# One core, four layers: row extremes moved inside attention passes, reciprocals as exp(-ln x), router biases added by broadcast, split parts stored as whole rows

## The chip, the cores and the metric

The kernel runs on 1 core of a Trainium2 chip. The metric is the device time of one execution in microseconds (us); of several runs the median counts. The engines are PE (TensorE), DVE (VectorE), ACT (ScalarE), POOL (GpSimd) and SP (SyncE, which here only issues DMAs). Each runs its own instruction stream; they meet at semaphores.

## The reference

Four layers work one after the other on x of 2 x 2048 tokens, 128 wide (T = 4096 columns); each layer adds an attention part and a feed-forward part to x. Only these parts bear on the change:

- Layer 1: `keys_weight = exp(...); keys_weight / cumsum(keys_weight); cumsum(keys_weight * keys) * values`, and a router whose logits are `x @ router_w + router_b + load_balancer`, with top 2 of 4 and a softmax.
- Layer 2 (the third): 16 heads of 8 channels, causal. Heads 0 to 5 are softmax(q k / sqrt(8)), heads 6 to 9 are hyperbolic, with `1 / (eps + arccosh(...))` as the score, heads 10 to 15 use q and k divided by their norms. A weight of +-1, sign(W), multiplies x as the feed-forward part.
- Layer 3: an attention of 32 head pieces whose softmax runs over columns, and a dense attention of 8 heads over which a router picks 3.

## The kernel before, in words

The kernel is a sequence of stages. Each stage is a `Scope` with one `Block`: it starts when the one before has ended on all engines, and most stages end with a wait for their own DMAs. What a stage takes is therefore paid in full; within a stage the engines overlap. `Steps` makes an engine wait for its own last instruction.

x lies on chip as 128 channels x 4096 tokens. Where float32 accuracy is wanted from bf16 matmuls, a value is split into three bf16 parts and the products are stacked along the contraction.

The stages that the change touches, in the order in which they run:

1. `cumulative_attention` (L751). On DVE alone, for each batch of 2048 tokens: a running sum, `reciprocal` (L764), two multiplies, a second running sum, a multiply and an addition, each a step.
2. `route_softmax` (L772). For each of 32 tiles of 128 tokens PE computes the logits (L633) and then adds the two bias vectors, each as a matmul with one row of ones (L635). DVE copies the 128 x 128 logits (L794) and ranks them.
3. `head_inputs` (L949). 16 chunks of 512 columns (q, then k) go through a software pipeline over PE, ACT, DVE and POOL. In one round DVE rotates chunk k (three operations), clips k-1 (L1046, waits for ACT's square root L1007, `timed`), scales k-2 (`reciprocal` L1053 after ACT's second square root L1011, `rooted`) and splits k-3 and k-4.
4. `row_extremes` (L1152), called twice: for the 6 dot heads (`dot_max`, row maxima) and, after both passes, for the 4 hyperbolic heads (`hyp_min`, row minima). For each head and batch, and each of 16 row tiles, PE writes up to 2048 scores of the causal part to PSUM (512 to a matmul, the last one masked by a 128 x 128 matmul, L1192), and DVE reduces them in one instruction (L1203) into one of two slots. `store_rows` writes the dot maxima to DRAM, from where the dot pass loads them as extra contraction rows.
5. `causal_pass` (L1213), for the dot heads and then for the cosine heads; `hyperbolic` uses it too, with a `chain`. It takes two heads and both batches at a time, a pair; there are three pairs in the dot and in the cosine pass. A pair has 40 key/query steps (`STEPS`, 10 to a query chunk on average), each for two batches: n and n+1. In one step PE writes the scores of n+2 and n+3 into a ring of three PSUM slots (L1274; where the step is diagonal also the masks, L1278), ACT takes exp of 128 x 1024 scores (L1319), and PE adds up P times values, two head slots each for n and n+1 (L1289, float32, 32 output columns each). At the end of each of the four query chunks DVE copies the sums (L1331). q and k are loaded anew for a pair when the pair before has been summed.
6. The stage `divide` (L1392): one `reciprocal` of 128 x 4096, a multiply, and sign(W) on ACT.
7. `project_parts` (L2153). q and k of layer 3 are split into three bf16 parts each, and SP stores every part in 16 pieces (L2219): 48 DMAs for q and 48 for k, in a DRAM layout (part, channel, tile, group, token) in which 128 tokens lie together.
8. `column_softmax_sums` (L1580). For each of 32 head pieces SP loads 24 blocks of 8 rows x 2048 (L1635), two pieces ahead; a row is 4096 bytes together. PE, DVE (row maxima, L1756) and ACT work through 16 row tiles of each piece.

SP's queue is in order in all of these: a load stands behind the waits that were issued before it.

Of the kernel before, what the change touches and what calls it, by code (L numbers as in the profile page):

```python
# [148 lines left out]
def cols(tile, c, n=CH):  # L149
    return tile[:, bass.ts(c, n)]  # L150
# [476 lines left out]
def router_logits(pe, ps, src, w, n, biases=None, ones=None):  # L627


    for t in range(NT):  # L630
        out = ps[:, t * n:(t + 1) * n]
        last = not biases
        mm = pe.matmul(out, src[:, t * 128:(t + 1) * 128], w, start=True, stop=last)  # L633
        for k, b in enumerate(biases or []):
            mm = pe.matmul(out, ones, b, start=False, stop=(k == len(biases) - 1))  # L635
    return mm
# [114 lines left out]
def cumulative_attention(nc, x, e, keys, values, one):  # L751

    with Scope(nc, "cumulative") as sc:
        sums = sc.sb("sums", [128, T])
        own, weighted = sc.sem("dve_step"), sc.sem("weighted")
        with nc.Block() as block:
            @block.vector
            def _(dve):
                steps = Steps(dve, own)
                ones = one.to_broadcast([128, S])  # L760
                for b in range(B):
                    at = slice(b * S, (b + 1) * S)
                    steps(dve.tensor_tensor_scan(sums[:, at], ones, e[:, at], 0.0, ALU.mult, ALU.add))
                    steps(dve.reciprocal(sums[:, at], sums[:, at]))  # L764
                    steps(dve.tensor_tensor(e[:, at], e[:, at], sums[:, at], ALU.mult))
                    steps(dve.tensor_tensor(e[:, at], e[:, at], keys[:, at], ALU.mult))
# [5 lines left out]
def route_softmax(nc, src, router, biases, ones_row, tri, w):  # L772

    with Scope(nc, "route1") as sc:
# [3 lines left out]
        ps = sc.ps("ps", [128, NT * NE1])  # L778
        own, logits_ready, shifted, exped = sc.sem("dve_step"), sc.sem("logits_ready"), sc.sem("shifted"), sc.sem("exped")
        with nc.Block() as block:  # L780
            @block.tensor
            def _(pe):
                router_logits(pe, ps, src, router, NE1, biases, ones_row).then_inc(logits_ready, 1)
# [7 lines left out]
            def _(dve):  # L791
                steps = Steps(dve, own)
                dve.wait_ge(logits_ready, 1)
                steps(dve.tensor_copy(logit[:, :, :].rearrange("p t e -> p (t e)"), ps[:, :]))  # L794
# [154 lines left out]
def head_inputs(nc, xn, W, cos, sin, jobs):  # L949
# [5 lines left out]
    names = ("projected", "rotated", "squared", "summed", "timed", "clipped", "rooted", "scaled", "high", "rested", "mid",  # L955
             "low", "t_high", "t_rested", "t_mid", "t_low", "stored", "dve_step")
    with Scope(nc, "hi") as sc:
        (projected, rotated, squared, summed, timed, clipped, rooted, scaled, high, rested, mid, low, t_high, t_rested, t_mid,
# [17 lines left out]
        with nc.Block() as block:  # L976
# [19 lines left out]
            def _(act):  # L996
                def square(n):
# [145 lines left out]
def load_stacks(sp, q_dst, k_dst, qd, kd, head, b, sem, rows=HD, at=0):  # L1143
# [5 lines left out]
    return 2  # L1149


def row_extremes(nc, name, loads, rows, heads, m, op, mask, ident_b):  # L1152

# [1340 lines left out]
```

## Time and profile before

| | |
|---|---|
| median of 3 runs | 7710.29 us (7709.41 to 7713.49) |
| the profiled execution | 7716.94 us, its span 7715.2 us |
| mean granted TensorE clock | 0.818 of full speed |
| busy share of the span | PE 69%, DVE 68%, ACT 50%, POOL 19% |
| stretch of layer 2 from its row maxima to its row minima | 2335 to 3357 us |

A row of a timeline gives start and duration in us, engine, line, operation, output<-input, and in brackets how long the engine had been idle and who ended that. "x4" is a merged run of four. A row of a windows view gives, for a stretch, its length and each engine's busy time with the number of instructions, then the granted PE clock as a share of 2.4 GHz, the DMA share and GB/s. PE's float32 matmuls stand as two instructions each.

### The profile page before, as it was taken

Reading aid. Unit: us, or ns where it says so; the run is one execution under the profiler, and the core shown is the slowest. Engines: PE = TensorE matmul, PEld = TensorE weight load, DVE = VectorE, ACT = ScalarE, POOL = GpSimd, SP = SyncE. Lnnn points to the kernel's source line nnn. Section 1 sums busy time; section 2 is a strip of 40 time slices with the busy share of each in tenths; the row PEclk is TensorE's granted clock in tenths of the full one; section 3 lists DMA queues with packets and bytes.
Section 4 is the critical chain, followed back from the end, with each engine's and each line's share of the span. In section 5 each row is a group of like instructions: output and inputs, shape, how many; then the busy total and the mean of one; then the engine's idle time right before and its main releaser. Section 6 shows DMA issues by size and latency. Waiting matters only on the chain. (4 is left out here: it accounts for less than half of the span.)

```text
span 7715.2 us, 82833 instructions
## 1 busy us (share of the span) xinstructions
PE 5338.0 (69%) x23111; PEld 1825.7 (24%) x23111; DVE 5234.0 (68%) x5896; ACT 3855.8 (50%) x5302; POOL 1488.6 (19%) x695
## 2 busy tenths in 40 slices
PE   5466669959746777743233326666665799999999
PEld 2122234333211111100000101111112344444443
DVE  3688744453478400478888649999994388888887
ACT  4333222223430366349889539999993233333333
POOL 0244400000010000000000000000000177777776
PEclk7777789969865688655555669999998799999999
DMA  0000000000012111100000021110112211111110
GB/s 16 4 0 0 4 19 0 14 0 0 4 68 47 25 23 26 35 19 0 12 1 0 34 45 22 22 22 19 20 22 78 91 28 28 28 28 28 28 26 13
DMA packets 75941, 174.05 MB, mean 23 GB/s; under 512 B 38626, under 2 KB 46958, under 8 KB 67278
## 3 DMA queue, kind: packets, MB, share of 16 engines
q1 hardware_dynamic: 75614, 170.09, 9.3%
q8 instruction: 157, 2.57, 0.1%
q14 instruction: 170, 1.39, 0.1%
HBM read 118.80 MB, written 51.23 MB: 22 GB/s over the span
## 5 line engine op out<-in xcount | busy, mean ns | idle before, releaser
L1705 ACT ACTIVATE cs_E<-cs_s_ps,cs_neg 128x1024 f32<-128x1024 f32 x1024 | 1140.7, 1114 | 120.8 <-DVE cs_neg L1756 120.7
L1756 DVE TENSOR_REDUCE cs_neg<-cs_s_ps 128x1 f32<-128x1024 f32 x1024 | 1173.0, 1216 | 27.1 <-PE cs_s_ps L1667 17.3
L2024 ACT ACTIVATE da_P<-da_P 128x1024 f32<-128x1024 f32 x512 | 541.2, 1057 | 932.1 <-DVE da_P L2099 913.2
L2065 POOL TENSOR_TENSOR da_psum<-da_psum,da_P 128x1024 f32<-128x1024 f32 x384 | 905.5, 2358 | 365.4 <-ACT da_P L2024 331.5
L2082 DVE TENSOR_REDUCE da_mx<-da_s_ps 128x1 f32<-128x1024 f32 x512 | 623.9, 1220 | 198.5 <-PE da_s_ps L1948 198.4
L1667 PE MATMUL cs_s_ps<-cs_q,cs_k 64*128 64x512 bf16 x2048 | 405.6, 394 | 413.2 <-ACT cs_E L1705 394.0
L1289 PE MATMUL hypb_o_ps<-hypb_P,hypb_vq 128*32 128x512 f32 (+3 forms) x640 | 193.6, 933 | 607.6 <-DVEq L1503 404.3
L2099 DVE TENSOR_TENSOR da_P<-da_s_ps,da_lift 128x1024 f32<-128x1024 f32 x512 | 600.7, 1215 | 4.9 <-PE da_s_ps L1952 3.4
L2062 POOL TENSOR_TENSOR da_psum<-da_P 128x1024 f32<-128x1024 f32 x64 | 150.3, 2349 | 2346.7 <-ACT da_P L2024 2346.6
L1948 PE MATMUL da_s_ps<-da_k,da_q 64*128 64x512 f32 x2048 | 553.2, 618 | 22.5 <-DMA da_v<-vf 15.9
L1678 PE MATMUL cs_r_ps<-cs_E,cs_w 128*32 128x512 f32 x4096 | 549.1, 610 | 1.3 <-DVE cs_w L1739 1.3
L1962 PE MATMUL da_o_ps<-da_P,da_v 128*64 128x512 f32 x2048 | 495.9, 605 | 0.0
L1952 PE MATMUL da_s_ps<-da_q,da_k 64*128 64x512 f32 x2048 | 482.8, 590 | 0.0
L478 PE MATMUL scan_y_ps<-scan_hC,consts 128*128 128x512 f32 x512 | 347.5, 816 | 143.9 <-POOL scan_hC L514 142.0
L514 POOL TENSOR_TENSOR scan_hC<-scan_h,scan_c_sb 128x1024 f32<-128x1024 f32 x128 | 301.4, 2355 | 642.6 <-DVE scan_h L537 642.6
L1667 PEld LDWEIGHTS cs_s_ps<-cs_q,cs_k 64*128 64x128 bf16 x2048 | 98.2, 93 | 1003.2 <-ACT cs_E L1705 976.2
L500 ACT ACTIVATE scan_dA<-mamba_dts,mamba_wt 128x1024 f32 x128 | 147.1, 1150 | 341.5 <-DVE scan_h L537 332.7
L1203 DVE TENSOR_REDUCE dot_max_mt<-dot_max_ps 128x1 f32<-128x128 f32 (+3 forms) x192 | 236.0, 1285 | 55.7 <-PE dot_max_ps L1192 53.1
L1076 POOL TENSOR_TENSOR hi_t_rest<-hi_time,hi_t_parts 128x512 f32<-128x512 f32 x16 | 18.9, 1182 | 1319.5 <-ACT hi_t_parts L1016 1319.5
L1952 PEld LDWEIGHTS da_s_ps<-da_q,da_k 64*128 64x128 f32 x2048 | 197.8, 187 | 240.0 <-issue 225.6
L1319 ACT ACTIVATE cos_P<-cos_s_ps 128x1024 f32<-128x1024 f32 (+1 forms) x240 | 196.0, 937 | 87.8 <-PE cos_s_ps L1278 80.9
L1948 PEld LDWEIGHTS da_s_ps<-da_k,da_q 64*128 64x128 f32 x2048 | 175.7, 186 | 223.0 <-DVE da_mx L2082 123.9
(425 smaller groups left out, 8987.7 us busy)
## 6 DMA issues: line engine op xcount, KB each, us to landing
da_q<-qf SPq DMA_DIRECT2D x32, 512.0 KB, 7.0
da_k<-kf SPq DMA_DIRECT2D x32, 512.0 KB, 9.0
cs_q<-q_parts SPq DMA_DIRECT2D x384, 32.0 KB
cs_k<-k_parts SPq DMA_DIRECT2D x384, 32.0 KB
qf<-fp_out SPq DMA_DIRECT2D x4, 2048.0 KB, 6.3
kf<-fp_out SPq DMA_DIRECT2D x4, 2048.0 KB, 6.3
vf<-pv_V SPq DMA_DIRECT2D x32, 256.0 KB, 3.4
da_v<-vf SPq DMA_DIRECT2D x16, 512.0 KB, 11.4
```

The costliest lines, as they stand in the source:

```text
L478: mm = pe.matmul(y_ps[:, k, q * CH:(q + 1) * CH], ident, hC[:, k, q * CH:(q + 1) * CH], start=first, stop=last)
L1667: mm = pe.matmul(s_ps[:, seg.slot(u, RING, 2), c * CH:(c + 1) * CH], k[half, p, i * 128:(i + 1) * 128], q[half, p, at], start=True, stop=True)
L1678: mm = pe.matmul(r_ps[32 * a:32 * a + 32, t // ST % 2, :], weight, E[:, seg.slot(t, E_RING), a // 2, (a % 2) * CH:(a % 2 + 1) * CH], start ...
L1705: act.activation(E[:, seg.slot(t, E_RING), h, :], s_ps[:, seg.slot(u, RING, 2), :], ACT.Exp, bias=neg[:, g, j, h:h + 1], accum_out=z[:, g, ...
L1756: dve.tensor_reduce(neg[:, g, j, h:h + 1], s_ps[:, seg.slot(u, RING, 2), :], AX.X, ALU.max, negate=True).then_inc(maxed, 1)
L1948: mm = pe.matmul(s_ps[:, slot, c, :], q[half(c), p, tile * 128:(tile + 1) * 128], k[half(c), p, part * CH:(part + 1) * CH], start=True, st ...
L1952: mm = pe.matmul(s_ps[:, slot, c, :], k[half(c), p, kt * 128:(kt + 1) * 128], q[half(c), p, (quad % CPB) * CH:(quad % CPB + 1) * CH], star ...
L1962: mm = pe.matmul(o_ps[half(c), :], v[:, p, 2 * u + c, :], P[:, g % RING, c, :], start=(u == 0), stop=(u == UNITS - 1))
L2024: act.activation(P[:, g % RING, :, :], P[:, g % RING, :, :], ACT.Exp).then_inc(exped, 1)
L2065: pool.tensor_tensor(psum[:, :, :], psum[:, :, :], P[:, g % RING, :, :], ALU.add).then_inc(pooled, 1)
L2082: dve.tensor_reduce(mx[:, g // UNITS % 2, g % UNITS // 2, g % 2:g % 2 + 1], s_ps[:, slot, :, :].rearrange("p c n -> p (c n)"), AX.X, ALU.m ...
L2099: dve.tensor_tensor(P[:, g % RING, :, :], s_ps[:, slot, :, :], lift[:, quad % 2, :].unsqueeze(1).to_broadcast([128, 2, CH]), ALU.add).then ...
```

## The change

- `cumulative_attention`: both running sums first; ACT computes Ln and Exp (scale -1) of them in chunks of 512 while DVE goes on; the two multiplies change order.
- `route_softmax`: the two biases are spread once (two matmuls at the start) and added by DVE in two broadcast additions.
- `head_inputs`: both square roots become Ln and Exp (scale 0.5 and -0.5), so the reciprocal on DVE goes.
- `row_extremes` goes. A new `paired_pass` replaces `causal_pass` for the cosine heads (now first), with the dot heads' row maxima inside, and for the dot heads, with the hyperbolic heads' row minima inside: four units of at most 512 columns each in a step. It loads pairs and items two ahead.
- `divide`: Ln and Exp on ACT in place of the reciprocal, without a preload of a table set.
- Layer 3's parts lie in DRAM as (part, 128, T): three stores each of 128 rows of 8192 bytes, and the loads of `column_softmax_sums` gather 8 x 16 pieces of 128 tokens.

```diff
 def cumulative_attention(nc, x, e, keys, values, one):
...
+                for c in range(NC):
+                    if c % CPB == 0:
+                        act.wait_ge(summed, c // CPB + 1)
+                    steps(act.activation(cols(inv, c), cols(sums, c), ACT.Ln))
+                    act.activation(cols(inv, c), cols(inv, c), ACT.Exp, scale=-1.0).then_inc(inverted, 1)
...
+                for at in batches:
+                    dve.tensor_tensor_scan(sums[:, at], ones, e[:, at], 0.0, ALU.mult, ALU.add).then_inc(summed, 1)
+                steps(dve.tensor_tensor(e[:, 0:S], e[:, 0:S], keys[:, 0:S], ALU.mult))
...
 def route_softmax(nc, src, router, biases, ones_row, tri, w):
...
+                for k, b in enumerate(biases):
+                    mm = pe.matmul(b_ps[:, k, :], ones_row, b, start=True, stop=True)
+                mm.then_inc(biases_ready, 1)
+                router_logits(pe, ps, src, router, NE1).then_inc(logits_ready, 1)
...
+                for k in range(len(biases)):
+                    spread = b_sb[:, k, :].unsqueeze(1).to_broadcast([128, NT, NE1])
+                    steps(dve.tensor_tensor(logit[:, :, :], logit[:, :, :] if k else logits, spread, ALU.add))
...
 def head_inputs(nc, xn, W, cos, sin, jobs):
...
-                    act.activation(time[:, n % 4, :], n_ps[:, n % 2, :], ACT.Sqrt, bias=W["inv_c"]).then_inc(timed, 1)
+                    steps(act.activation(time[:, n % 4, :], n_ps[:, n % 2, :], ACT.Ln, bias=W["inv_c"]))
+                    act.activation(time[:, n % 4, :], time[:, n % 4, :], ACT.Exp, scale=0.5).then_inc(timed, 1)
...
-                    act.activation(f[:, n % 4, :], f[:, n % 4, :], ACT.Sqrt).then_inc(rooted, 1)
+                    steps(act.activation(f[:, n % 4, :], f[:, n % 4, :], ACT.Ln))
+                    act.activation(f[:, n % 4, :], f[:, n % 4, :], ACT.Exp, scale=-0.5).then_inc(rooted, 1)
...
-                    steps(dve.reciprocal(f[:, n % 4, :], f[:, n % 4, :]))
...
+def paired_pass(nc, name, loads, rows, pairs, head0, values, o_dram, z_dram, mask_b, ident_b, ext):
...
+    SP_RING, P_RING, M_RING, PER_N = 2, 4, 3, 2
+    chunks = [(i, o, min(CH, (i + 1) * 128 - o)) for i in range(ST) for o in range(0, (i + 1) * 128, CH)]
...
+                sp.wait_ge(cleared, 4)
+                get(0)
+                get_item(0)
+                get_item(1)
+                get(1)
...
+            @block.tensor
...
+                def extreme(u):
+                    x, (i, o, w) = u // len(chunks), chunks[u % len(chunks)]
+                    if u % len(chunks) == 0:
+                        pe.wait_ge(m_loaded[x % 2], (x // 2 + 1) * 16 * m_dma[0])
+                    if u >= M_RING:
+                        pe.wait_ge(reduced, u - M_RING + 1)
...
+                    mm = pe.matmul(m_ps[:, u % M_RING, 0:w], qm[half(u % 2), x % 2, i * 128:(i + 1) * 128],
+                                   km[half(u % 2), x % 2, o:o + w], start=True, stop=not diagonal)
+                    if diagonal:
+                        mm = pe.matmul(m_ps[:, u % M_RING, w - 128:w], ident_b, ext["mask"], start=False, stop=True)
...
+                    for n in range(0, nh, 2):
+                        if n + 2 < nh:
+                            score(hp, n + 2)
+                            score(hp, n + 3)
+                        for u in range(PER_N * n, min(PER_N * (n + 2), n_units[hp])):
+                            extreme(first_unit[hp] + u)
+                        weigh(hp, n)
+                        weigh(hp, n + 1)
...
+            @block.vector
...
+                for tile in (q[:, :, :, :], k[:, :, :, :], qm[:, :, :], km[:, :, :]):
+                    dve.memset(tile, 0.0).then_inc(cleared, 1)
...
+                def extreme(u):
...
+                    dve.wait_ge(m_scored, u + 1)
+                    dve.tensor_reduce(mu[:, x % 2, i, o // CH:o // CH + 1], m_ps[:, u % M_RING, 0:w], AX.X, ext["op"]).then_inc(reduced, 1)
+                    if u % len(chunks) == len(chunks) - 1:
...
+                        dve.wait_ge(reduced, u + 1)
+                        dve.tensor_reduce(ext["m"][:, at:at + ST], mu[:, x % 2, :, :], AX.X, ext["op"]).then_inc(kept, 1)
...
-        row_extremes(nc, "dot_max", dot_loads, 48, N_DOT, m, ALU.max, masks["neg_qk"], ident_b)
-        store_rows(nc, "dot_m", m[:, :], B * N_DOT * ST, m_dot, ident_b, True)
...
+        paired_pass(nc, "cos", cos_loads, 48, (HEADS - N_DOT - N_HYP) // 2, N_DOT + N_HYP, values, o_dram, z_dram, masks["neg_kq"], ident_b,
+                    dict(items=[pairs_of(hp) for hp in range(N_DOT // 2)], loads=dot_loads, rows=48, heads=N_DOT, m=m, op=ALU.max,
+                         mask=masks["neg_qk"], none=-3e38))
+        store_rows(nc, "dot_rows", m[:, :], B * N_DOT * ST, m_dot, ident_b, True)
...
+        paired_pass(nc, "dot", dot_b_loads, 51, N_DOT // 2, 0, values, o_dram, z_dram, masks["neg_kq"], ident_b,
+                    dict(items=[pairs_of(0), pairs_of(1), []], loads=hyp_loads, rows=54, heads=N_HYP, m=m_least, op=ALU.min,
+                         mask=masks["big_qk"], none=3e38))
...
-            small(nc, "divide", [("dve", lambda e: e.reciprocal(z[:, :], z[:, :])),
+            small(nc, "divide", [("act", lambda e: e.activation(z[:, :], z[:, :], ACT.Ln)),
+                                 ("act", lambda e: e.activation(z[:, :], z[:, :], ACT.Exp, scale=-1.0)),
...
-                                sp.dma_start(dst[at, p, :], src[stack[slot], :, bass.ds(head, 1), :].rearrange("x e n -> x (e n)"))\
-                                  .then_inc(loaded[p], 16)
+                                sp.dma_start(dst[at, p, :].rearrange("x (c e t) -> x c e t", c=16, e=1),
+                                             src[stack[slot], :, :, bass.ds(head, 1), :]).then_inc(loaded[p], 16)
...
-            (W["W" + n], 1.0, W["b" + n], [(q, g, dram[q, :, :, c, :]) for q in range(3) for c, g in enumerate(groups)])
+            (W["W" + n], 1.0, W["b" + n], [(q, slice(0, 128), dram[q, :, :]) for q in range(3)])
```

## Rows read from the trace of the kernel before

**Rows 1.** Timeline, start of `cumulative_attention`, DVE.

```profile
1615.02 4.42 DVE L763 TENSOR_TENSOR_SCAN cumulative_sums<-consts,l1a_e 128x2048 f32<-128x2048 f32 x1 [25.15 <-PEq L227]
1619.48 12.95 DVE L764 RECIPROCAL cumulative_sums<-cumulative_sums 128x2048 f32<-128x2048 f32 x1
1632.47 2.29 DVE L765 TENSOR_TENSOR l1a_e<-l1a_e,cumulative_sums 128x2048 f32<-128x2048 f32 x1
```

**Rows 2.** Timeline, Ln and Exp of one chunk of 512 in layer 3's norm.

```profile
4410.06 0.67 ACT L184 ACTIVATE ln_rstd<-ln_ps,consts  x1
4410.85 0.63 ACT L186 ACTIVATE ln_rstd<-ln_rstd  x1
```

**Rows 3.** Timeline, the two routers' logits: layer 0's on PE, layer 1's copy.

```profile
1094.44 13.84 PE L633 MATMUL route_ps<-moe_wt,xn 128*128 128x32 f32 x64 [13.48 <-PEq L141]
...
1724.40 0.29 DVE L794 COPY route_logit<-route_ps 128x128 f32<-128x128 f32 x1 [47.12 <-PE route_ps L635]
```

**Rows 4.** Timeline, one round of `head_inputs` in the q half, DVE.

```profile
2188.09 0.69 DVE L1046 TENSOR_SCALAR hi_f<-hi_n_ps 128x512 f32<-128x512 f32 x1 [1.27 <-ACT hi_time L1007]
2188.70 0.48 DVE L1051 TENSOR_SCALAR hi_time<-hi_time,l2w_wt 128x512 f32<-128x512 f32 x1
2189.21 3.35 DVE L1053 RECIPROCAL hi_f<-hi_f 128x512 f32<-128x512 f32 x1
```

**Rows 5.** Timeline: the reciprocal of `divide`, and a table load in `hyp_m`.

```profile
4336.52 25.75 DVE L1392 RECIPROCAL l2o_z<-l2o_z 128x4096 f32<-128x4096 f32 x1 [20.74 <-PEq L141]
...
3357.33 1.28 ACT L1417 ACT_TABLE_LOAD   x1
```

**Rows 6.** The page, parts 5 and 6: Exp of 1024 columns on chip; 2 MB stores.

```profile
L2024 ACT ACTIVATE da_P<-da_P 128x1024 f32<-128x1024 f32 x512 | 541.2, 1057 | 932.1 <-DVE da_P L2099 913.2
...
qf<-fp_out SPq DMA_DIRECT2D x4, 2048.0 KB, 6.3
```

**Rows 7.** Timeline, end of `project_parts`: last split, k's stores, next stage.

```profile
4439.31 1.89 DVE L2196 TENSOR_TENSOR l3p_parts<-l3p_rest,l3p_parts 128x512 bf16<-128x512 f32 x3
...
4478.82 47.67 SPq L2219 DMA_DIRECT2D k_parts<-l3p_parts  x48
4529.95 0.50 PEld L237 LDWEIGHTS l3v_ps<-xn,l3w_wt 128*128 128x128 f32 x2 [95.25 <-issue]
```

**Rows 8.** Timeline: start of `column_softmax_sums`, and layer 3's load of small pieces.

```profile
4543.08 1.76 DVE L1716 MEMSET cs_k<- 128x2048 uint32 x1 [0.38 <-issue]
...
4558.45 1.46 PE L1667 MATMUL cs_s_ps<-cs_q,cs_k 64*128 64x512 bf16 x6 [19.18 <-DMA cs_k<-k_parts]
...
5849.94 27.83 SPq L145 DMA_DIRECT2D l3a_r<-r  x16
5888.30 4.42 DVE L1801 TENSOR_TENSOR l3a_a<-l3a_a,l3a_r 128x4096 f32<-128x4096 f32 x1 [41.58 <-PEq L141]
```

**Rows 9.** Windows: row maxima, dot pass, cosine pass, row minima, column softmax.

```profile
2335.00:2597.00 262.00, 182.48 (x672) 42.39 (x672) 238.03 (x204) 0.00 (x0) 0.00 (x0) 0.50 0.19 36
2606.50:2894.00 287.50, 218.03 (x1632) 57.82 (x1632) 8.30 (x12) 199.57 (x243) 4.05 (x8) 0.87 0.12 23
2894.00:3177.00 283.00, 221.22 (x1632) 57.77 (x1632) 8.31 (x12) 196.04 (x240) 3.99 (x7) 0.86 0.12 23
3177.00:3357.00 180.00, 121.60 (x448) 28.25 (x448) 159.03 (x137) 0.00 (x0) 0.00 (x0) 0.50 0.19 40
4600.00:5000.00 400.00, 277.83 (x1932) 56.07 (x1932) 389.69 (x454) 369.41 (x663) 0.00 (x0) 1.00 0.11 21
```

**Rows 10.** Timeline, PE in the cosine pass: a plain step, then a diagonal one.

```profile
2968.53 0.61 PE L1274 MATMUL cos_s_ps<-cos_q,cos_k 48*128 48x512 bf16 x4
2969.07 1.36 PE L1289 MATMUL cos_o_ps<-cos_P,cos_vq 128*32 128x512 f32 x8
...
2972.20 0.39 PE L1274 MATMUL cos_s_ps<-cos_q,cos_k 48*128 48x512 bf16 x2
...
2973.28 1.06 PE L1289 MATMUL cos_o_ps<-cos_P,cos_vq 128*32 128x512 f32 x8
```

**Rows 11.** Groups by shape, DVE, row maxima: widest single chunk and narrowest.

```profile
L1203 DVE TENSOR_REDUCE dot_max_mt<-dot_max_ps 128x1 f32<-128x512 f32 x12 | 8.3, 692 | 2.4 <-PE dot_max_ps L1192 2.4
...
L1203 DVE TENSOR_REDUCE dot_max_mt<-dot_max_ps 128x1 f32<-128x128 f32 x12 | 3.5, 291 | 46.3 <-PE dot_max_ps L1192 44.9 <-DVE l_m L1205 1.4
```

**Rows 12.** Timeline, first matmul of the cosine pass.

```profile
2905.53 0.61 PE L1274 MATMUL cos_s_ps<-cos_q,cos_k 48*128 48x512 bf16 x2 [20.65 <-DMA cos_k<-k_stack]
```

More of the change, by code:

```diff
@@ L622, in build, with router_logits @@
             store(nc, [(io["out"].rearrange("(t p) d -> p t d", p=128), acc[:, :, :])])
-def router_logits(pe, ps, src, w, n, biases=None, ones=None):
+def router_logits(pe, ps, src, w, n):
     for t in range(NT):
[L631 to L635, printed above, removed]
+        mm = pe.matmul(ps[:, t * n:(t + 1) * n], src[:, t * 128:(t + 1) * 128], w, start=True, stop=True)
     return mm
@@ L753, in cumulative_attention, with _ @@
     with Scope(nc, "cumulative") as sc:
-        sums = sc.sb("sums", [128, T])
-        own, weighted = sc.sem("dve_step"), sc.sem("weighted")
+        sums, inv = sc.sb("sums", [128, T]), sc.sb("inv", [128, T])
+        own, weighted, act_steps = sc.sem("dve_step"), sc.sem("weighted"), sc.sem("act_step")
+        summed, inverted = sc.sem("summed"), sc.sem("inverted")
         with nc.Block() as block:
+            @block.scalar
+            def _(act):
+                steps = Steps(act, act_steps)
+                act.preload_act_table_set("natural_log_exp_and_others")
+                for c in range(NC):
[3 more added lines that the diff above has]
+                    act.activation(cols(inv, c), cols(inv, c), ACT.Exp, scale=-1.0).then_inc(inverted, 1)
             @block.vector
@@ L760, in _ @@
                 ones = one.to_broadcast([128, S])
[L761 to L766, printed above, removed]
+                batches = [slice(b * S, (b + 1) * S) for b in range(B)]
+                for at in batches:
+                    dve.tensor_tensor_scan(sums[:, at], ones, e[:, at], 0.0, ALU.mult, ALU.add).then_inc(summed, 1)
+                steps(dve.tensor_tensor(e[:, 0:S], e[:, 0:S], keys[:, 0:S], ALU.mult))
+                for b, at in enumerate(batches):
+                    if b:
+                        dve.wait_ge(summed, b + 1)
+                        steps(dve.tensor_tensor(e[:, at], e[:, at], keys[:, at], ALU.mult))
+                    dve.wait_ge(inverted, CPB * (b + 1))
+                    steps(dve.tensor_tensor(e[:, at], e[:, at], inv[:, at], ALU.mult))
                     steps(dve.tensor_tensor_scan(sums[:, at], ones, e[:, at], 0.0, ALU.mult, ALU.add))
@@ L996, in _ @@
             def _(act):
+                act.preload_act_table_set("natural_log_exp_and_others")
+                steps = Steps(act, act_step)
                 def square(n):
@@ L1395, in causal_attention, with hyperbolic @@
             linear(nc, "proj_o", [dict(terms=[(W["Wo"], y), (W["bin"], xn)], dst=x, by="dve", bias=W["proj_b"], add=x)])
-def hyperbolic(nc, C, W, qd, kd, qtd, ktd, m_hyp, values, o_dram, z_dram, io, ident_b, masks):
+def hyperbolic(nc, C, W, loads, m, m_hyp, values, o_dram, z_dram, io, ident_b, masks):
     least = float(np.float32(1.0 + 1e-7))
     rows = 54
-    def loads(sp, q, k, head, b, sem):
-        return (load_stacks(sp, q, k, qd, kd, head + N_DOT, b, sem) +
-                load_stacks(sp, q, k, qtd, ktd, head, b, sem, rows=1, at=48))
     with Scope(nc, "hyp") as sc:
-        m = sc.sb("m", [128, B * N_HYP * ST])
         t = sc.sb("t", [128, B * N_HYP * ST])
-        row_extremes(nc, "hyp_min", loads, rows, N_HYP, m, ALU.min, masks["big_qk"], ident_b)
         per_head = m[:, :].rearrange("p (b h i) -> p h b i", b=B, h=N_HYP)
```

203 lines of the change are left out of this document (138 added, 65 removed).

## The prediction

> **What bounds the kernel now.** The page's 40 slices come first: no engine is full throughout, each stretch has its own limit. Since stages follow one another, I read each changed stage by its timeline, and layer 2's middle by the windows view. The reader should see four patterns. In `cumulative_attention` and `divide` DVE works alone, and reciprocals are most of it [rows 1, 5]. In layer 1's router DVE waits 47.1 us for PE [rows 3]. In `project_parts` the last split ends at 4441.2 and the next stage starts at 4530.0; between them SP issues stores, 48 in 47.7 us [rows 7]. In layer 2's middle, row maxima and minima keep DVE 88 to 91% busy and ACT not at all, the two passes keep ACT 69% and DVE 3% busy [rows 9]: two complementary halves, end to end, 2335 to 3357 us, 1022 us.
>
> **The small parts.** The sum is made against the profiled execution, 7716.9 us, which lies 6.6 above the median of 7710.3; the difference carries over to the median.
>
> *Running sums.* Two reciprocals of 12.95 us go: -25.9 [rows 1]. ACT needs 0.79 + 0.63 = 1.42 us for Ln and Exp of 512 columns [rows 2], 5.7 for a batch; beside it DVE has the second running sum (4.4) and a multiply (2.3). Without that cover 5.7 would be paid once.
>
> *Router.* The same loop without biases takes 13.8 us for 32 outputs a tile, also on a PE that had been idle [rows 3]. The difference to 47.1 over 32 tiles makes 1.04 us for a tile's two bias matmuls; once remains, and one more addition like the copy (0.3). 47.1 - 13.8 - 1.0 - 0.3: -32.0.
>
> *Head inputs.* A round is bound by DVE; 3.35 us go [rows 4]. But Sqrt (0.67, as the Ln) becomes Ln and Exp (1.42): the wait of 1.27 before the clip grows by 0.75. Next is the second pair: ready 1.42 after the first, when DVE has done the clip (0.69) and, for q only, the product (0.48), so it waits 0.3 or 0.8; I take 0.5. 16 x (3.35 - 0.75 - 0.5): -34, between -29 and -43.
>
> *Divide.* 25.75 us go [rows 5]. 1024 columns on chip take 1.06 [rows 6], 512 take 0.63 [rows 2]; so 4096 take 1.06 + 6 x 0.43 = 3.6, twice. Without a preload Ln and Exp each had a table load of 1.28 in `hyp_m`, of which one stands [rows 5]. 25.75 - 7.2 - 2.6: -15.9.
>
> *Stores of layer 3.* Six stores of 1 MB. 2 MB landed in 6.3 us [rows 6], so k's 3 MB take 9.4; q's go beside the projection of k. Leaving the stage is bounded by 0 and by today's 3.5 from the last issue to the next stage [rows 7]; I take 3.5, as all of that remains. 88.8 - 9.4 - 3.5: -75.9.
>
> *Loads of the column softmax.* A load has 128 pieces of 256 bytes in place of 8 of 4096. The nearest row: 16 loads of 256 pieces of 512 bytes took 38.4 us, 1.2 for 128 pieces [rows 8]. 24 loads then take 28.8 where 13.6 passed from the memset to the first matmul: +15, at least 0. Later heads' loads are two ahead and hide behind 40.4 us a head ((5849.9 - 4558.4) / 32 [rows 8]).
>
> Together **-168.7**.
>
> **The passes.** One step of `paired_pass`: PE writes scores (S), four extreme units, then weighs (W); DVE reduces the units. Three slots: a step's last unit waits for the reduction of its first, and the next step's first unit stands on PE behind this last unit, W and S. With full-width units DVE has then three left, 3 x 0.69 [rows 11], less than PE's way round, so the chain sets the period:
> - last unit. Four score matmuls take 0.54, so 0.27 a pair of row halves; a diagonal step 1.08 [rows 10], so a mask adds 0.14 with its change of array shape. Eight of ten last units are masked, and they are a quarter narrower: 0.33;
> - W 1.0 and S 0.54 [rows 10]; on the diagonal, by columns, 0.63 and 0.88; mean 1.53;
> - first unit 0.39 to its end [rows 10] and 0.05 to start DVE (the gap between steps in rows 1);
> - its reduction 0.69, mean over widths 0.64 [rows 11], and 0.05 back.
>
> Sum 2.99, so 3.0: 120 us for 40 steps. A pair adds four copies of the sums behind the reductions (0.69 each, width as in rows 11), four item ends (a small reduction with two waits, 0.4), and two exps (1.06) at the change of pair: **127 us**. ACT needs 65 [rows 9], so it is covered. Bounds: DVE alone, 24 x 0.69 + 4 x (0.69 + 0.56 + 0.43 + 0.29) = 24.5 an item (interpolated between rows 11), 98 a pair, 102 with copies and item ends; above, see the third rival.
>
> What encloses the pairs: SP's first load waits for four memsets, 24576 bf16 columns at 1.76 us for 4096 [rows 8], 11 us; then 11.5 to the first matmul (2905.5, from 2894.0) [rows 12]; the first item's loads stand behind the pair's eight, 0 to half of 11.5, I take 4; PE at half clock at first, 4. 30.5 together, 3 more in the dot pass with its extra loads. The end takes 9.1 (20.65 - 11.5 [rows 12]). SP's loads of item x+2 wait for item x and have a quarter of a pair; no pair reloads at its start any more. The dot pass's third pair has no items: between ACT's 65 and today's 87.5 with its reload ((283 - 11.5 - 9.1) / 3), I take 75.
>
> Cosine 30.5 + 381 + 9 = 420.5; dot 33.5 + 254 + 75 + 9 = 371.5; `store_rows` stays, 9.5 (2597 to 2606.5). 801.5 against 1022 [rows 9]: **-220.5**. In all -389: 7328 for the profiled execution, **7321** for the median.
>
> **Rivals.**
> 1. *DVE is the bound* (102 a pair): if PE gets ahead, the three slots never empty. Five pairs less 25 each: 7196. For it: PE lays scores and sums over one another [rows 10]. Against: the last unit's wait is written into the ring.
> 2. *PE keeps the half clock in both passes.* Both extremes stages ran at 0.50 throughout, with PE busy 68 to 70% and waiting for DVE [rows 9], as here. At most 2.25 us of the period double; fill does not (a score pair took 0.61 at half clock [rows 12], 0.39 at full), so +2.0 a step, 400 for 200 steps, 30 for the free pair: 7751, **slower**. It decides from a period of 4.95 us (389 / 200 more). Against: the column softmax ran at 1.00 with PE 69% busy and DVE the bound [rows 9], and the passes are at 0.86 despite idle loads. The Trainium skill, "TensorE: Matmul & The Clock Gate" (Part 1), has the clock follow PE's recent busyness, which leaves both open.
> 3. *Changes of array shape cost the whole fill*, 0.39 less 0.21 of streaming (512 columns at 2.4 GHz) = 0.18. A step has 5.2 (two for W, two for each of 1.6 masks); 0.13 more each makes 3.7 a step: 7461. Against: a mask cost 0.14 in all [rows 10]. The Trainium skill, "TensorEngine Tiling (Array Packing)" (Key Properties), says that a change of tiling mode drains the engine; that rule speaks for this rival, and the trace's diagonal step only in part.
> 4. *The small loads fill a head.* At twice the price of rows 8, 24 loads take 57.6, 17.2 above a head, for 31 heads: 7854, slower from 53 us (40.4 + 389 / 31). Against: even stores of 256 pieces went out at 1.0 us each [rows 7]. The Trainium skill, "DMA: Bandwidth & Descriptors" (Specifications), puts line rate at 512 bytes and more and names read-modify-write below; no row shows such loads.
>
> **Numbers.** My chain 0.56 (own range 7270 to 7390, a period of 2.8 to 3.3), DVE 0.17, shapes 0.14, half clock 0.08, loads 0.05. Low end: DVE's case, 7190. High end: the shapes' case, 7470; left out are the last two and the tails. A measurement tells some 0.2% (15 us) from none: faster 0.87 (the first three), slower 0.11 (most of the last two), same 0.02.
>
> **What would show it.** Right: in the cosine pass DVE reductions of 512 columns at 0.69 with short gaps ended by PE, a first unit every 3.0 us, PE clock near 1.0, 127 us a pair; no wait for loads in the column softmax after its first head; about 13 us from the last split to the next stage; rounds of `head_inputs` near 8 us. Wrong: gaps on PE ended by DMA in the column softmax, 0.5 as clock in the passes, or reductions back to back.

## The result, and the profile after

The changed kernel takes 7341.8 us (median of 4 runs, 7330.2 to 7346.3) against 7711.0 before (4 runs, 7709.4 to 7713.5): a ratio of 0.952, 95% interval 0.950 to 0.954. The forecast was 7321 within 7190 to 7470. The profiled execution took 7330.2, its span 7328.4; against the profiled execution of before (7716.9) that is -386.8, where the steps of the forecast add up to -389. So stage by stage, between the same landmarks of the two timelines:

| stretch | before | after | change | forecast |
|---|---|---|---|---|
| running sums and router, to the next stage's first matmul | 122.0 | 64.1 | -57.9 | -57.9 |
| head inputs, to the next stage's first matmul | 189.7 | 176.0 | **-13.7** | -34 |
| extremes and passes of layer 2 | 1021.9 | 792.8 | -229.1 | -220.5 |
| `hyp_m` and its rows | 13.7 | 8.8 | -4.9 | 0 |
| `divide`, from its loads on | 44.4 | 25.9 | -18.5 | -15.9 |
| layer 3's parts and their stores | 113.9 | 34.2 | -79.7 | -75.9 |
| column softmax | 1309.0 | 1324.4 | +15.4 | +15 |
| all else | | | +1.6 | 0 |

Two of these say more than their sums: the head inputs won less than half of what was forecast, and the column softmax comes to the forecast by another way than the forecast's. That the steps add up to the forecast is in part luck: what the head inputs missed, 20 us, the passes, `hyp_m`, `divide` and the stores won beyond theirs (8.6, 4.9, 2.6 and 3.8).

Timeline of the running sums and the router, DVE, ACT and PE (columns as in the rows of before): the reciprocals of [rows 1] are gone, ACT's Ln and Exp of 512 columns take 1.2 us together, and both lie beside DVE's second scan. The logits without biases take 13.81 us where DVE waited 47.12 [rows 3]; one broadcast addition takes 0.29.

```profile
1615.13 8.74 DVE L770 TENSOR_TENSOR_SCAN cumulative_sums<-consts,l1a_e 128x2048 f32<-128x2048 f32 x2 [25.15 <-PEq L227]
1619.59 0.63 ACT L761 ACTIVATE cumulative_inv<-cumulative_sums 128x512 f32<-128x512 f32 x1 [3.22 <-DVE cumulative_sums L770]
1620.25 0.63 ACT L762 ACTIVATE cumulative_inv<-cumulative_inv 128x512 f32<-128x512 f32 x1
...
1652.37 13.81 PE L631 MATMUL route_ps<-l_wt,xn 128*128 128x4 f32 x64
...
1666.29 0.29 DVE L815 TENSOR_TENSOR route_logit<-route_ps,route_b_sb 128x128 f32<-128x128 f32 x1 [13.65 <-PE route_ps L631]
```

Timeline of a round of the head inputs, DVE and POOL, answering to [rows 4]. The wait before the clip has grown from 1.27 to 1.93, the second pair of Ln and Exp costs 0.17, and DVE's two splits (L1086, L1090) take 1.64 each. Before, each took 0.68 to 0.69, but for the last chunk's two, which had no reciprocal beside them (1.63 and 1.64).

```profile
2115.06 0.69 DVE L1072 TENSOR_SCALAR hi_f<-hi_n_ps 128x512 f32<-128x512 f32 x1 [1.93 <-ACT hi_time L1032]
...
2116.32 0.55 DVE L1079 TENSOR_SCALAR hi_f<-hi_f,l2w_wt 128x512 f32<-128x512 f32 x1 [0.17 <-ACT hi_f L1037]
...
2117.51 1.64 DVE L1086 TENSOR_TENSOR hi_rest<-hi_a,hi_parts 128x512 f32<-128x512 f32 x1
2119.07 1.64 DVE L1090 TENSOR_TENSOR hi_parts<-hi_rest,hi_parts 128x512 bf16<-128x512 f32 x1
...
2117.33 1.28 POOL L1101 TENSOR_TENSOR hi_t_rest<-hi_time,hi_t_parts 128x512 f32<-128x512 f32 x1 [6.80 <-ACT hi_t_parts L1042]
2118.57 1.60 POOL L1105 TENSOR_TENSOR hi_t_parts<-hi_t_rest,hi_t_parts 128x512 bf16<-128x512 f32 x1
```

Timeline of POOL in a round of before: its two subtractions lay inside the reciprocal, which ran from 2178.90 to 2182.25.

```profile
2179.38 1.16 POOL L1076 TENSOR_TENSOR hi_t_rest<-hi_time,hi_t_parts 128x512 f32<-128x512 f32 x1 [8.04 <-ACT hi_t_parts L1016]
2180.49 1.16 POOL L1080 TENSOR_TENSOR hi_t_parts<-hi_t_rest,hi_t_parts 128x512 bf16<-128x512 f32 x1
```

Windows of the whole cosine and dot passes, answering to the first four of [rows 9]: 282.6 and 194.5 us of DVE and 203.6 and 201.8 us of ACT now lie in the same stretches, at a mean clock of 0.91 and 0.94.

```profile
2263.10:2686.00 422.90, 339.67 (x2304) 101.41 (x2304) 282.55 (x510) 203.64 (x240) 5.66 (x7) 0.91 0.19 38
2694.40:3055.90 361.50, 283.72 (x2080) 84.36 (x2080) 194.52 (x346) 201.81 (x241) 5.69 (x7) 0.94 0.19 39
```

Windows of two pairs, each from the last copy of the pair before to its own: the cosine pass's third, which begins at half clock (0.76 over its first 16.6 us), and the dot pass's second, at full clock throughout.

```profile
2550.30:2677.70 127.40, 108.58 (x762) 33.04 (x760) 90.45 (x168) 67.33 (x80) 0.00 (x0) 0.97 0.10 21
2851.60:2976.00 124.40, 106.75 (x770) 33.25 (x768) 90.42 (x168) 67.65 (x81) 0.00 (x0) 1.00 0.17 37
```

Timeline of PE in the cosine pass, from one step's last unit to that of the next: PE waits 0.57 us for DVE's reduction (L1458) ahead of these fourth units (0 to 0.62 over the steps of a pair), and for no other unit of a step.

```profile
2344.55 0.28 PE L1417 MATMUL cos_m_ps<-cos_km,cos_qm 64*128 64x256 bf16 x1 [0.57 <-DVE cos_mu L1458]
2344.77 0.23 PE L1420 MATMUL cos_m_ps<-l2w_masks,ident_b 128*128 128x128 bf16 x1
2344.93 1.06 PE L1405 MATMUL cos_o_ps<-cos_P,cos_vq 128*32 128x512 f32 x8
2345.92 0.61 PE L1391 MATMUL cos_s_ps<-cos_q,cos_k 64*128 64x512 bf16 x4
...
2347.53 0.33 PE L1417 MATMUL cos_m_ps<-cos_km,cos_qm 64*128 64x384 bf16 x1 [0.57 <-DVE cos_mu L1458]
```

Timeline of `hyp_m`, of `divide` and of the end of layer 3's parts. ACT changes from the first row's L1559 to L1560 with no table load between them, where before 1.28 stood [rows 5]; the next load (L1671) comes after `hyp_m`, and `divide` has none either. After the last splits three stores and 9.6 us of waiting are left of the 88.8 of [rows 7].

```profile
3055.86 0.31 ACT L1559 ACTIVATE hyp_t<-l_m_least 128x128 f32<-128x128 f32 x1 [8.51 <-DVE l_m_least L1558]
3056.20 0.40 ACT L1560 ACTIVATE hyp_t<-hyp_t,consts 128x128 f32<-128x128 f32 x1
...
3064.87 1.28 ACT L1671 ACT_TABLE_LOAD   x1 [5.47 <-PEq L1131]
...
4029.49 3.62 ACT L1541 ACTIVATE l2o_z<-l2o_z 128x4096 f32<-128x4096 f32 x1 [22.37 <-PEq L141]
4033.14 3.62 ACT L1542 ACTIVATE l2o_z<-l2o_z 128x4096 f32<-128x4096 f32 x1
...
4112.69 1.90 DVE L2338 TENSOR_TENSOR l3p_parts<-l3p_rest,l3p_parts 128x512 bf16<-128x512 f32 x3
4114.62 1.76 SPq L2359 DMA_DIRECT2D k_parts<-l3p_parts  x3
4124.24 2.07 PE L237 MATMUL l3v_ps<-xn,l3w_wt 128*128 x2 [15.31 <-PEq L2306]
```

Timeline of the column softmax: its first matmul, and DVE at a turn of the loop. PE, DVE and ACT run 2 heads and then a loop of 6 heads five times; DVE waits 3.95 us at the loop's head and again 1.47 one instruction later.

```profile
4156.66 1.46 PE L1810 MATMUL cs_s_ps<-cs_q,cs_k 64*128 64x512 bf16 x6 [23.29 <-DMA cs_k<-k_parts]
...
4473.00 0.17 DVE L1871 TENSOR_TENSOR cs_gap<-cs_low,cs_neg 128x16 f32<-128x16 f32 x1
4477.13 1.22 DVE L1899 TENSOR_REDUCE cs_neg<-cs_s_ps 128x1 f32<-128x1024 f32 x1 [3.95 <-issue]
4479.82 2.36 DVE L1899 TENSOR_REDUCE cs_neg<-cs_s_ps 128x1 f32<-128x1024 f32 x2 [1.47 <-issue]
```

From one head's copy of its sums to the next one's it is 39.5 to 39.9 us, before and after (the last aside), but the four heads with a turn take 42.5 to 43.4 before and 45.1 to 46.1 after. Before, DVE waited once at each turn, 2.85 to 3.50 us; after, it waits 3.22 to 4.02 and then 1.20 to 2.09.

### The profile page after: what moved, and what is told of

Read it like the earlier page. It is cut to its first block and busy times, and to the rows that moved or that the text cites. A ratio compares the mean times of both kernels' runs of the same rounds, so it can differ in the third digit from the quotient of the medians.

```text
span 7328.4 us, 80755 instructions
## 1 busy us (share of the span) xinstructions
PE 5187.8 (71%) x22987; PEld 1792.4 (24%) x22987; DVE 5223.5 (71%) x6369; ACT 3898.5 (53%) x5346; POOL 1499.8 (20%) x695
## 5 line engine op out<-in xcount | busy, mean ns | idle before, releaser
L2090 PE MATMUL da_s_ps<-da_k,da_q 64*128 64x512 f32 x2048 | 553.4, 618 | 22.8 <-DMA da_v<-vf 15.4
L1458 DVE TENSOR_REDUCE cos_mu<-cos_m_ps 128x1 f32<-128x512 f32 (+1 forms) x480 | 262.2, 604 | 129.4 <-PE cos_m_ps L1417 87.9
L1446 ACT ACTIVATE cos_P<-cos_s_ps 128x1024 f32<-128x1024 f32 (+1 forms) x240 | 203.6, 893 | 205.6 <-PE cos_s_ps L1395 117.2
L1446 ACT ACTIVATE dot_P<-dot_s_ps 128x1024 f32<-128x1024 f32 (+1 forms) x240 | 201.8, 894 | 173.5 <-PE dot_s_ps L1395 117.3
## 6 DMA issues: line engine op xcount, KB each, us to landing
da_k<-kf SPq DMA_DIRECT2D x32, 512.0 KB, 10.6
```

The lines of the kernel that those rows point to most:

```text
L1446: act.activation(P[:, n % P_RING, :, lo:CH], s_ps[:, n % SP_RING, :, lo:CH], ACT.Exp).then_inc(exped, 1)
L2090: mm = pe.matmul(s_ps[:, slot, c, :], q[half(c), p, tile * 128:(tile + 1) * 128], k[half(c), p, part * CH:(part + 1) * CH], start=True, st ...
```

## Experiments

Each alters the changed kernel. Times are medians, against its 7341.8.

### The head inputs

**POOL put off.** POOL starts on the splits of the time part when DVE has rotated the next chunk:

```diff
 pool.wait_ge(t_high, n + 1)
+pool.wait_ge(rotated, min(n + 5, total))
...
 pool.wait_ge(t_mid, n + 1)
+pool.wait_ge(rotated, min(n + 6, total))
```

> The changed kernel, but POOL starts its two subtractions of a round of the head inputs only when DVE has ended the next round's rotation, so that they fall into DVE's wait for ACT (1.93 us) instead of beside DVE's own two splits; DVE's and ACT's instructions and waits stay. Theory (DVE's splits, two operands from on-chip memory, take 1.64 us instead of 0.69 because POOL works on two such operands at the same time): the splits come back to 0.69, a round falls from 9.64 to about 7.75 us, the stage loses 16 x 1.9 = 30 us, and the program stands near 7300. Rival 1 (the splits are slow because ACT now writes and reads the same parts at that moment): ACT still does so, splits stay near 1.6, time unchanged. Rival 2 (POOL, put off, becomes late itself): DVE waits for POOL or for ACT behind POOL, rounds stay at 9.6 or more.

Measured: 7313.7 (7306.4 to 7331.1). Timeline of POOL and DVE in a round: POOL works in DVE's wait, at 1.15 us, and DVE's splits are back at 0.69.

```profile
2121.92 1.15 POOL L1102 TENSOR_TENSOR hi_t_rest<-hi_time,hi_t_parts 128x512 f32<-128x512 f32 x1 [5.45 <-DVE hi_a L1065]
...
2126.15 0.69 DVE L1086 TENSOR_TENSOR hi_rest<-hi_a,hi_parts 128x512 f32<-128x512 f32 x1
2126.76 0.69 DVE L1090 TENSOR_TENSOR hi_parts<-hi_rest,hi_parts 128x512 bf16<-128x512 f32 x1
```

A round takes 7.71 us (clip to clip) instead of 9.64, as the theory has it. The stage's stretch shrinks from 176.0 to 153.9, by 22 and not 30: 23 of DVE's 32 splits fall by 0.96 us each. Three were quick before, and in the last rounds no rotation is left to put POOL into, so that six stay at 1.64. ACT's copies lie where they lay, which rules out the first rival.

**DVE does POOL's part.** The two subtractions move from POOL's stream into DVE's, behind its own.

```diff
 dve.tensor_tensor(rest[:, n % 4, :], a[:, n % 4, :], part(parts, n, 0), ALU.subtract).then_inc(rested, 1)
+dve.wait_ge(t_high, n + 1)
...
+dve.tensor_tensor(t_rest[:, n % 4, :], time[:, n % 4, :], part(t_parts, n, 0), ALU.subtract).then_inc(t_rested, 1)
```

> The changed kernel, but DVE does POOL's two subtractions of a round of the head inputs as well, right after its own; POOL has nothing to do there. Theory (working beside POOL costs DVE 1.92 us a round): DVE's splits take 0.69 again, four instead of two, so a round falls by 1.92 and grows by 2 x 0.6: 8.9 us against 9.64, 10 us less in the stage although DVE has more to do. Rival (the two splits are slow for another cause, and what the shifted POOL of the other run won was the shift): splits stay at 1.6, a round is about 12, 40 us more.

Measured: 7334.8 (7325.6 to 7338.0). The timeline of DVE has four splits of 0.68 to 0.69 and a round of 8.92 (clip at 2109.86, the next at 2118.78); the stretch takes 165.4, 10.6 less, as expected; the medians, 7.0 apart, have overlapping runs, so the stretch decides. DVE alone is faster at four subtractions than at two with POOL helping.

### The passes

**Weighs apart.** PE's order in a step becomes scores, two units, one batch's weigh, two units, the other's.

```diff
-for u in range(PER_N * n, min(PER_N * (n + 2), n_units[hp])):
-    extreme(first_unit[hp] + u)
-weigh(hp, n)
-weigh(hp, n + 1)
+for m in (n, n + 1):
+    for u in range(PER_N * m, min(PER_N * (m + 1), n_units[hp])):
+        extreme(first_unit[hp] + u)
+    weigh(hp, m)
```

> The changed kernel, but PE's order within a step of the two passes is scores, two extreme units, weigh n, two units, weigh n+1, in place of four units and then both weighs. Theory (the period of 3.0 us is the chain: last unit, both weighs, scores, first unit, its reduction): the chain is cut in two, DVE's reductions (some 24.5 us an item, 102 us a pair with copies and item ends) become the bound, a pair falls from 127 us to between 102 and 115, and five pairs give 60 to 125 us: 7220 to 7280. Rival 1 (each change of array shape costs 0.13 us or more beyond what I counted): a step has two changes more, so at least 0.26 us of the gain of 0.3 to 0.6 a step goes, and it stands above 7290. Rival 2 (DVE bound already): nothing changes.

Measured: 7389.3 (7381.3 to 7404.0), 47 slower. No theory of mine foresaw it. The timeline of PE shows why:

```profile
2344.52 0.38 PE L1417 MATMUL cos_m_ps<-cos_km,cos_qm 64*128 64x512 bf16 x2
...
2344.98 1.05 PE L1405 MATMUL cos_o_ps<-cos_P,cos_vq 128*32 128x512 f32 x4
2345.97 0.39 PE L1417 MATMUL cos_m_ps<-cos_km,cos_qm 64*128 64x512 bf16 x2
2346.29 1.05 PE L1405 MATMUL cos_o_ps<-cos_P,cos_vq 128*32 128x512 f32 x4
```

One batch's two weighing matmuls (x4, as each stands as two instructions) take 1.05 us, as long as the four of both batches (x8) did in one go. n and n+1 write to different quarters of PE's columns and run beside one another; put apart, each pays the whole time. That the wait for DVE is gone (PE waits for none in these rows) is lost against 1 us more per step.

**Scores in the middle.** The weighs stay together, the scores go between the pairs of units.

```diff
+units = range(PER_N * n, min(PER_N * (n + 2), n_units[hp]))
+for u in units[:2]:
+    extreme(first_unit[hp] + u)
 if n + 2 < nh:
     score(hp, n + 2)
     score(hp, n + 3)
-for u in range(PER_N * n, min(PER_N * (n + 2), n_units[hp])):
+for u in units[2:]:
     extreme(first_unit[hp] + u)
```

> The changed kernel, but PE's order within a step of the two passes is two extreme units, the next step's scores, two units, and both weighs together. The run that put the weighs apart showed four weighing matmuls of one batch taking 1.05 us, as long as the eight of both batches, so weighs n and n+1 run beside one another in PE's four column quarters and must stay together. Theory (the period of 3.0 us is the chain last unit, weighs, scores, first unit, reduction): with the scores between the pairs of units the chain no longer holds weighs and scores in one piece; DVE's 102 us a pair is next, a pair falls from 127.4 to between 104 and 116, five pairs give 57 to 117 us, so 7225 to 7285 in median. Rival 1 (PE's own sum is the bound, about 2.5 us a step and more by the diagonals): 116 to 127 a pair. Rival 2 (exp, which now gets its scores later, becomes what the weighs wait for): PE waits for ACT ahead of the weighs and the pair stays at 127 or grows.

Measured: 7238.4 (7236.2 to 7239.1). Timeline of PE, and a window of one pair's length in the cosine pass, from the first copy of the sums in the second pair to that in the third:

```profile
2341.91 0.39 PE L1417 MATMUL cos_m_ps<-cos_km,cos_qm 64*128 64x512 bf16 x2
2342.14 0.60 PE L1391 MATMUL cos_s_ps<-cos_q,cos_k 64*128 64x512 bf16 x4
2342.57 0.74 PE L1417 MATMUL cos_m_ps<-cos_km,cos_qm 64*128 64x512 bf16 x2
...
2343.40 1.06 PE L1405 MATMUL cos_o_ps<-cos_P,cos_vq 128*32 128x512 f32 x8
```

```profile
2417.10:2523.50 106.40, 102.80 (x770) 32.56 (x768) 90.63 (x169) 67.62 (x81) 0.00 (x0) 1.00 0.20 42
```

At full clock a pair falls from 124.4 to 106.4 with the same instructions, so the chain did set the period. Five pairs make 90 of the 96 us that the passes lost; the rest goes with the clock, which in this execution stayed at full in every pair but the first of each pass. What binds next is not quite what the theory said: PE is busy for 102.8 of 106.4 us, DVE for 90.6. The size fits the chain, the next bound is the first rival's.

**Fourth unit last.** Scores, three units, both weighs, one unit.

```diff
-for u in range(PER_N * n, min(PER_N * (n + 2), n_units[hp])):
+for u in units[:3]:
     extreme(first_unit[hp] + u)
 weigh(hp, n)
 weigh(hp, n + 1)
+for u in units[3:]:
+    extreme(first_unit[hp] + u)
```

> The changed kernel, but the fourth unit of a step comes after both weighs: scores, three units, both weighs, one unit. Theory (chain): the wait of 0.57 us of PE for the first unit's reduction lies ahead of the fourth unit, and the weighs now fill it; DVE bound, a pair between 104 and 116, 7225 to 7285 in median. Rival (each unit that stands alone after weighs adds a change of array shape that costs as much as the wait): a pair stays near 127. If only the order of scores mattered, this run would not gain where the one with the scores in the middle does.

Measured: 7269.6 (7258.1 to 7272.7), a pair 115.1. Filling the wait ahead of the fourth unit with the weighs also wins, at the upper end of what was expected. Part of the distance to the run before is clock: this pair ran at 0.58 over its first 18.4 us, where the other's took 11.3 at full clock.

### The column softmax

**Loads later.**

```diff
-wait(sp, scored, (it * 2 + (p + 1)) * (2 * ST), sp_waits)
+wait(sp, scored, (it * 2 + (p + 1)) * (2 * ST) + 8, sp_waits)
```

> The changed kernel, but the column softmax's loads for head n+2 start four row tiles (some 10 us) later than the end of head n's scores, so that they no longer coincide with the turn of the engines' loop, which comes every six heads at just that point. Theory (the four heads with a turn take 5.9 us more than the others, 3.2 before the change, because the engines fetch the loop's instructions beside 24 loads of small pieces): those heads fall to at most the 3.2 of before, some 11 us in all, 7330 or a little under it in median. Rival (the loads as such make the heads longer, wherever they lie): the 2.7 us a turn stay or move to another head. If loads of 18 us started 10 us later landed too late, PE would wait for them in each head.

Measured: 7339.9 (7334.5 to 7342.7), a difference that these runs can't tell from none. The heads with a turn fall to 43.7 to 44.0, not to the 43 of before; that is two thirds of the theory's gain in them, and nothing moved to other heads. DVE's first wait at a turn is back at 2.79 to 2.99. The stage's heads took 7.7 us less, the first head's loads 2.6 more, and the dot pass of this execution 8.3 more than in the first profile.

**The old loads and stores.** Layer 3's DRAM layout, stores and loads as before the change (three places, as in the diff of the change, reversed).

> The changed kernel, but layer 3's parts are stored and loaded as before the change (48 stores a job, loads of rows of 4096 bytes). Theory (the small loads lengthen the loop's turns, and the first head's loads): the projection of the parts is 80 us longer again, the four heads with a turn come back from 45 to 46 us to about 42.5 to 43.5, the first matmul comes 4 us sooner, the last heads are unchanged: +64, 7406 in median. Rival (the turns grew because the code lies elsewhere, or by chance): the turns stay at 45 to 46 us, 7417 or more.

Measured: 7412.2 (7406.7 to 7424.2). The parts take 111.9, the first matmul comes at 17.3 us into the stage instead of 21.6, and the heads with a turn take 44.1 to 44.4: between the theory's 43 and the rival's 45. The timeline of DVE at a turn tells the two waits apart:

```profile
4562.42 1.23 DVE L1899 TENSOR_REDUCE cs_neg<-cs_s_ps 128x1 f32<-128x1024 f32 x1 [2.97 <-PE cs_s_ps L1810]
4564.98 2.36 DVE L1899 TENSOR_REDUCE cs_neg<-cs_s_ps 128x1 f32<-128x1024 f32 x2 [1.33 <-PE cs_s_ps L1810]
```

Over the four turns the first wait is 2.81 to 2.97, no longer than before the change, and the second, 1.33 to 1.58, has stayed. So the small pieces lengthen the first wait, which is about half of what the turns grew by.

**The loop moved.** DVE counts up a semaphore of no use 24 times ahead of its loop.

```diff
+for _ in range(24):
+    dve.sem_inc(pad, 1)
 steps = Steps(dve, own)
```

> The changed kernel, but ahead of the column softmax DVE increments a semaphore that nobody waits for 24 times, which only moves the place of its loop in its instruction stream. In the changed kernel and with the old loads DVE waits twice at a turn, at the loop's head (2.7 to 3.9 us) and again one instruction later (1.2 to 1.5 us); before the change it waited once (2.8 to 3.4). Theory (instructions come in blocks, and a block now ends just behind the loop's head, so two fetches follow one another): with the head moved the second wait goes, and the four heads with a turn fall from 45 to 46 us to about 44. Rival (the second wait comes from PE's or ACT's own fetch): DVE still waits a second time and the heads stay at 45 to 46.

Measured: 7338.7 (7329.4 to 7356.7). Timeline of DVE at the same turn: one wait, and then three reductions in a row.

```profile
4492.20 0.17 DVE L1874 TENSOR_TENSOR cs_gap<-cs_low,cs_neg 128x16 f32<-128x16 f32 x1
4496.63 3.49 DVE L1902 TENSOR_REDUCE cs_neg<-cs_s_ps 128x1 f32<-128x1024 f32 x3 [4.25 <-issue]
```

The second wait is gone at all four turns, the first is 3.54 to 4.34, and the four heads take 43.4 to 44.2. So the second wait, about the other half of the longer turns, depends on the place of DVE's loop in its instruction stream, which lies elsewhere in the changed kernel than before. No run had both the old loads and the moved loop. The median is unchanged within its spread: in this execution the first head's loads took 3.3 us more than in the first profile, and the passes some 9.

**The loop written out.** `FIRST, LOOP = 2, 30` in place of `2, 6`.

> The changed kernel, but the column softmax's loop of six heads is written out: one pass of 30 heads, so no turn of the loop lies between heads. Theory (the longer heads, 45.1 to 46.1 us against 39.5, pay for the turn): all heads take 39.5 to 39.8, 24 us less, 7318 in median. Rival (the fetch of the instructions is slowed by the loads whether or not there is a turn): the waits spread over more heads, and less than half of the 24 us is won.

Measured: 7310.9 (7306.3 to 7323.4). No head has a turn, and all but the last take 39.3 to 39.6; the stage falls by 30 us, more than the turns' 24, since the heads inside lose 0.2 each too.

### Together, and once more

> The changed kernel with three edits of the runs before together: POOL's subtractions in the head inputs put off into DVE's wait (-22 us in that stage's window), scores between the two pairs of units in the passes (-96 us in their windows), and the column softmax's loop written out (-30 us). The stages follow one another, so if each gain belongs to its own stage the three add up: -148 against a median of 7341.8, 7194. If one of them lives on another's waiting (a clock that falls in the next stage, loads that crowd elsewhere), it stands above 7210.

Measured: **7180.9** (5 runs, 7169.8 to 7186.7), a ratio to before of 0.931 (0.930 to 0.932). POOL put off, scores in the middle and the loop written out take 161 us from the changed kernel's median. Of the 149 between the two profiled executions the windows of the three stages make 21.9, 92.7 and 30.0, so the gains add up. The median came 13 below the 7194 expected; 12 of these lie between the changed kernel's profiled execution, the fastest of its runs, and its median.

> The changed kernel once more, unaltered, beside the others on one chip, to see what one and the same program varies by: its first runs gave 7330 to 7346. If the variation lies in how long PE is at half clock at the start of a pair (a pair took 124 to 137 us with the same instructions), the stages other than the two passes and the column softmax stay within 2 us and these make up the difference.

Measured: 7340.7 (5 runs, 7338.4 to 7358.1). The expectation holds in part. Of its profiled execution's 10 us over the first profile, the passes make 3.7 and the column softmax's start 2.5, but 2.6 lie between layer 1's router and the head inputs, more than the 2 I had allowed, and the column softmax won 2.2 back after its start. The windows of the cosine pass's second pair, first and second query chunk, show the same instructions at two clocks, 47.4 us in the first profile and 39.8 in this one:

```profile
2416.00:2434.50 18.50, 17.13 (x87) 4.80 (x89) 8.82 (x17) 6.72 (x10) 0.00 (x0) 0.56 0.80 153
2434.50:2463.40 28.90, 26.34 (x161) 7.23 (x158) 18.30 (x35) 13.05 (x16) 0.00 (x0) 0.81 0.13 28
```

```profile
2427.10:2440.70 13.60, 11.51 (x91) 4.34 (x91) 8.77 (x18) 6.82 (x11) 0.00 (x0) 1.00 1.05 172
2440.70:2466.90 26.20, 22.67 (x159) 6.87 (x157) 18.12 (x35) 12.89 (x16) 0.00 (x0) 0.93 0.20 49
```

## Why the prediction was right, and where it was not

*The passes: right, by its own chain.* Between the fourth units at 2344.55 and 2347.53 lie 0.38 for the unit and its mask, 0.99 and 0.44 for weighs and scores, 0.42 for the first unit to DVE's start, 0.69 and 0.06 for its reduction and the way back: 2.98, forecast 2.99. A pair at full clock throughout takes 124.4, one that starts at half clock 127.4 and more; the forecast was 127. Cutting the chain wins 18 us a pair. The third rival falls because the period fits without a surcharge for changes of shape, the first because DVE was busy for 282.6 of 422.9 us, the second by clocks of 0.91 and 0.94. What the forecast had too dear: the pair itself, by 2.6; waiting for the first item's loads (0.3 us in the cosine pass and 1.9 in the dot pass instead of 4); and the free pair (72.5 instead of 75).

*Head inputs: the failing step.* The step "3.35 us go, the wait of 1.27 grows by 0.75, the second pair waits 0.3 or 0.8" came near in each number (the wait grew by 0.66, the second pair waits 0.17 in the q half and 0.49 in the k half). Its error was to take the other DVE instructions of the round as fixed. The reciprocal had been the cover of POOL's two subtractions; with it gone they fall on DVE's two splits, which then take 1.92 us more a round. The rows say how: a split begun at 2117.51 ends at 2119.15, 0.54 after POOL's first instruction, and the next at 2120.71, 0.54 after POOL's second, so each ends about one split after POOL has let go (0.61 from one start to the next where POOL is away). It holds the other way round too: POOL's second subtraction begins at 2118.57, while DVE's first split is not done, and takes 1.60 instead of 1.16. The Trainium skill, "SBUF — State Buffer" (Who interferes with whom), has this rule: DVE and GpSimd share one pair of ports as an exclusive lock; a DVE instruction with two inputs from SBUF contends with a GpSimd instruction that reads there, and one with at most one such input, outside the two-port performance modes, does not. The trace agrees, in the splits, and in the reciprocal, which ran beside POOL at its 3.35. With POOL put off the stage falls by 35.8 against before (189.7 to 153.9), forecast 34: the rest of the step came out.

*Column softmax: right sum, wrong reason.* The forecast charged +15 to the first head's loads, at 1.2 us a load. They took 17.7 us from the first issue to the first matmul, 0.74 a load: +4.1. The other 11 came at the loop's four turns, which the prediction did not look at, though their waits stood in the trace of before. About half is shown to come with the small pieces (DVE's first wait) and half with the code's place (its second). Why a turn costs a wait at all is argued, not shown. The Trainium skill, "Advanced Engine Details and Errata" (ISA Cache), says that the instruction cache of an engine (TensorE's is larger) has only two lines of 256 instructions each. The trace counts 95 instructions of DVE's stream in a head, 570 in a loop of six; that such a loop has to be fetched anew at each turn fits that, and so does the loop written out, but no row here shows the fetches themselves.

*`hyp_m` and `divide`.* The forecast left two table loads of 1.28 in `divide` and did not touch `hyp_m`. ACT loads a table set at 2076.0, at the start of the head inputs, and none again until 3064.9, behind `hyp_m`: four loads of 1.28 go there, 5.1 in all, which is its -4.9. `divide` has none, which is the 2.6 between -18.5 and -15.9. The Trainium skill, "ScalarE: Activation LUTs" (Table sets: the hidden batching unit), says that Ln and Exp share a set; these rows agree.

*The stores* were sized right; 9.6 us were left behind the last split, where 9.4 were counted for the stores; of the 3.5 kept for leaving the stage little remained. Running sums and router fit to the tenth in their sum (-26.3 and -31.7, forecast -25.9 and -32.0).

*Profile against median.* The steps matched the pair of profiled executions; the medians differ by 369, 20 less than the 389 forecast for them. The one of before was the longest shown, the one after the shortest. In eight profiles with unaltered passes the dot pass alone took 361 to 374 us, with the half clock at the start of a pair as in the windows above. In place of the forecast's 4 us a pass, half clock cost some 4 to 11 at the first pair (130.5 to 137.8 from its first scores, where a later pair at full clock takes 126.3), and a later pair can have it too. Why the same stream sometimes starts at half clock stays open.

## What to carry to other kernels

When an instruction is taken from an engine, ask what used to run beside it: here an operation of POOL that was free next to a one-input instruction was paid for next to one with two inputs. When a ring and an in-order engine form a chain, write the period down, and then look for other ready work to put into the chain's wait; here the order of the same instructions was worth 100 us. Work that PE runs beside other work, here two batches in different columns, must be issued together, or it is paid twice.

## What the hardware showed that was not expected

- Weighing matmuls on two of four column quarters took as long (1.05 us for two matmuls) as on all four (1.06 for four).
- DVE and POOL, each with two operands from on-chip memory, slowed a DVE split from 0.69 to 1.64 us, and POOL's subtractions from 1.16 to between 1.20 and 1.62.
- A turn of a long loop cost 3 to 8 us on the bound engine, 1.2 to 2.1 of it by where the loop's head lay in the instruction stream.
- Loads of 128 pieces of 256 bytes cost 0.74 us each at the stage's start (0.69 to 0.87 in the other profiles), not the 1.2 taken from pieces of 512 bytes in [rows 8].
